# Router scores of an expert layer: which operand stands still in TensorE

### What is the reference?

```python
x = x + _L0_xattn_ref(_layernorm(x), ctx_512, ...)
z = _layernorm(x)                                   # (8, 512, 256)
logits = jnp.einsum('bsd,de->bse', z, router_w) + router_b      # router_w is (256, 8)
top_vals, top_idx = jax.lax.top_k(logits, 2)
gating = softmax(where(chosen, logits, -1e30))
# every token then goes to its two experts, and the outputs are summed by gating
x = x + out
x = x + _L1_xattn_ref(_layernorm(x), ctx_512, ...)
x = x + _L1_ffn_ref(_layernorm(x), ...)
```

### What does the change do?

Eight rounds of 512 tokens take the place of sixteen rounds of 256. The 64 transposes of the tokens stay, gathered by feature half into banks of 512 columns. In the products `rw` (128 x 8) is now stationary and 512 turned tokens move, which gives the scores as 8 rows of 512. ScalarE copies these to SBUF, and 32 transposes (8 x 128 to 128 x 8) put them into the bank where VectorE reads them.

```diff
@@ -1264,7 +1264,8 @@
         slot = sb("slot", [P, TOPK * NT], U32)
         z = sb("z", [P, NT, ZW])
         second_gate = sb("second_gate", [P, NT])
-        zT = sb("zT", [P, 2, 2, KD, P])
+        zT = sb("zT", [P, 2, KD, S])
+        logits_T = sb("logits_T", [E, 2, S])
         logits = sb("logits", [P, NT, E])
         same, cand = sb("same", [P, NT, E]), sb("cand", [P, NT, E])
         top = sb("top", [P, TOPK, NT])
@@ -1280,7 +1281,8 @@
         slot_f = sb("slot_f", [P, TOPK * NT])
         past = sb("past", [P, SLOT_TILES, E - 1])
         tile_f = sb("tile_f", [P, SLOT_TILES])
-        zT_bank = [ctx.enter_context(nc.psum_tensor(f"r_zT_bank{i}", [P, 2, KD, P], F32)) for i in range(2)]
+        zT_bank = [ctx.enter_context(nc.psum_tensor(f"r_zT_bank{i}", [P, S], F32)) for i in range(KD)]
+        logit_T_bank = ctx.enter_context(nc.psum_tensor("r_logit_T_bank", [E, S], F32))
         logit_bank = ctx.enter_context(nc.psum_tensor("r_logit_bank", [P, NT, E], F32))
         rank_bank = ctx.enter_context(nc.psum_tensor("r_rank_bank", [P, TOPK * NT, E], F32))
         count_bank = ctx.enter_context(nc.psum_tensor("r_count_bank", [P, TOPK * NT, E], F32))
@@ -1291,6 +1293,8 @@
         turned = sem("turned")
         zT_ready = sem("zT_ready")
         scored = sem("scored")
+        scores_kept = sem("scores_kept")
+        scores_turned = sem("scores_turned")
         gap_ready = sem("gap")
         gap_exp_ready = sem("gap_exp")
         chosen_ready = sem("chosen")
@@ -1329,7 +1333,7 @@
                                     ALU.add).then_inc(z_ready, 1)
                 chain = Chain(dve, chain_sem)
                 dve.wait_ge(load, 16 * loads)
-                dve.wait_ge(scored, NT // 2)
+                dve.wait_ge(scores_turned, B)
                 chain.then(v.tensor_tensor(logits[:, :, :], logit_bank[:, :, :],
                                            rb[:, :].unsqueeze(1).broadcast_to([P, NT, E]), ALU.add))
                 expert_wide = expert[:, :].unsqueeze(1).broadcast_to([P, NT, E])
@@ -1397,36 +1401,58 @@
 
             @block.scalar
             def _(act):
-                for j in range(NT // 2):
-                    act.wait_ge(turned, j + 1)
-                    reached(act, scored, j - 1)
-                    nc.scalar.activation(zT[:, j % 2, :, :, :], zT_bank[j % 2][:, :, :, :],
-                                         ACT.Copy).then_inc(zT_ready, 1)
+                def keep_scores(b):
+                    act.wait_ge(scored, b + 1)
+                    reached(act, scores_turned, b - 1)
+                    nc.scalar.activation(logits_T[:, b % 2, :], logit_T_bank[:, :],
+                                         ACT.Copy).then_inc(scores_kept, 1)
+
+                for b in range(B):
+                    for k in range(KD):
+                        act.wait_ge(turned, b * KD + k + 1)
+                        reached(act, scored, b - 1)
+                        nc.scalar.activation(zT[:, b % 2, k, :], zT_bank[k][:, :], ACT.Copy).then_inc(zT_ready, 1)
+                    if b > 0:
+                        keep_scores(b - 1)
+                keep_scores(B - 1)
                 act.wait_ge(gap_ready, 1)
                 nc.scalar.activation(gap_exp[:, :], gap[:, :], ACT.Exp).then_inc(gap_exp_ready, 1)
 
             @block.tensor
             def _(pe):
-                def turn(j):
-                    pe.wait_ge(z_ready, 2 * j + 2)
-                    reached(pe, zT_ready, j - 1)
-                    for t in range(2):
-                        for k in range(KD):
-                            last = nc.tensor.transpose(zT_bank[j % 2][:, t, k, :], z[:, 2 * j + t, k * P:(k + 1) * P],
-                                                       ident)
-                    last.then_inc(turned, 1)
+                def turn(b):
+                    pe.wait_ge(z_ready, (b + 1) * TB)
+                    for k in range(KD):
+                        reached(pe, zT_ready, (b - 1) * KD + k + 1)
+                        for t in range(TB):
+                            last = nc.tensor.transpose(zT_bank[k][:, t * P:(t + 1) * P],
+                                                       z[:, b * TB + t, k * P:(k + 1) * P], ident)
+                        last.then_inc(turned, 1)
+
+                def score(b):
+                    pe.wait_ge(zT_ready, (b + 1) * KD)
+                    reached(pe, scores_kept, b)
+                    for k in range(KD):
+                        last = nc.tensor.matmul(logit_T_bank[:, :], rw[:, k, :], zT[:, b % 2, k, :],
+                                                start=k == 0, stop=k == KD - 1)
+                    last.then_inc(scored, 1)
+
+                def turn_scores(b):
+                    pe.wait_ge(scores_kept, b + 1)
+                    for t in range(TB):
+                        last = nc.tensor.transpose(logit_bank[:, b * TB + t, :],
+                                                   logits_T[:, b % 2, t * P:(t + 1) * P], ident[0:E, 0:E])
+                    last.then_inc(scores_turned, 1)
 
                 pe.wait_ge(load, 16 * loads)
                 turn(0)
-                for j in range(NT // 2):
-                    if j + 1 < NT // 2:
-                        turn(j + 1)
-                    pe.wait_ge(zT_ready, j + 1)
-                    for t in range(2):
-                        for k in range(KD):
-                            last = nc.tensor.matmul(logit_bank[:, 2 * j + t, :], zT[:, j % 2, t, k, :], rw[:, k, :],
-                                                    start=k == 0, stop=k == KD - 1)
-                    last.then_inc(scored, 1)
+                for b in range(B):
+                    if b + 1 < B:
+                        turn(b + 1)
+                    score(b)
+                    if b > 0:
+                        turn_scores(b - 1)
+                turn_scores(B - 1)
                 pe.wait_ge(ones_ready, 1)
                 pe.wait_ge(chosen_ready, 1)
                 columns = chosen[:, :, :, :].rearrange("p k t e -> p (k t e)")
```

### What did one profiled run look like?

One profiled execution on the slowest core, in us unless ns is written; L12 is line 12 of the kernel. 1 busy time (PEld: TensorE's weight loads), 2 busy tenths in 40 slices (PEclk: granted clock), 3 DMA queues, 4 the chain that ended last, 5 costly groups with the idle time before them and its releaser, 6 DMA issues. The chain is left out here.

```text
span 2056.4 us, 32834 instructions
## 1 busy us (share of the span) xinstructions
PE 1702.9 (83%) x11268; PEld 1197.8 (58%) x11268; DVE 1520.9 (74%) x2642; ACT 1187.8 (58%) x1774; POOL 788.4 (38%) x609
## 2 busy tenths in 40 slices
PE   2999999999451069999999992699999999579997
PEld 1444444444441069999999992344444444279997
DVE  4788888876537067777777774488888888489996
ACT  2477777767110056677667761277777776356553
POOL 3222322220007656677676663211222220035553
PEclk9699999999655589999999996599999999789998
DMA  5744444463204377777777764544444442200000
GB/s 161 208 120 110 120 121 116 120 177 85 84 17 163 113 242 209 206 207 205 210 211 213 215 169 107 138 120 122 125 114 119 124 116 56 88 6 16 21 21 21
DMA packets 180357, 262.96 MB, mean 128 GB/s; under 512 B 19488, under 2 KB 115232, under 8 KB 180256
## 3 DMA queue, kind: packets, MB, share of 16 engines
q1 hardware_dynamic: 155872, 232.65, 38.4%
q0 software_dynamic: 14304, 18.69, 5.0%
q10 hardware_dynamic: 10080, 10.30, 1.9%
HBM read 168.90 MB, written 92.16 MB: 127 GB/s over the span
## 5 line engine op out<-in xcount | busy, mean ns | idle before, releaser
L547 DVE TENSOR_REDUCE mx_l<-side_bank_l 128x1 f32<-128x512 f32 x1024 | 653.2, 685 | 134.4 <-PE side_bank_l L638 123.3
L473 ACT ACTIVATE probs_l<-s_bank_l 128x1024 f32<-128x1024 f32 x512 | 502.8, 1023 | 125.1 <-PE s_bank_l L629 120.7
L638 PE MATMUL side_bank_l<-ks_l,qs_l 48*128 48x512 f32 x1024 | 388.3, 483 | 26.7 <-DMA ks_l<-rowsK_l 23.1
L638 PEld LDWEIGHTS side_bank_l<-ks_l,qs_l 48*128 48x128 f32 x1024 | 168.9, 191 | 294.5 <-DVE mx_l L547 170.4
L629 PE MATMUL s_bank_l<-qs_l,ks_l 49*128 49x512 f32 x1024 | 271.3, 442 | 5.0 <-DMA qs_l<-mrow_l 3.5
L1594 POOL TENSOR_TENSOR e_w_lo<-e_w_raw,e_w_hi 128x512 fp32r<-128x512 f32 x156 | 240.5, 1555 | 85.5 <-ACT e_w_hi L1640 83.8
L647 PE MATMUL o_bank_l<-probs_l,v_ones_l 128*32 128x512 f32 x2048 | 272.9, 606 | 0.1
L1640 ACT ACTIVATE e_w_hi<-e_w_raw 128x512 fp32r<-128x512 f32 x312 | 193.5, 622 | 60.6 <-DMA e_w_raw<-w_dram 60.6
L1652 ACT ACTIVATE e_h_bank<-e_h_bank,e_b 128x256 f32<-128x256 f32 x312 | 139.2, 446 | 113.6 <-PE e_h_bank L1739 113.6
L1709 DVE CAST e_h_hi<-e_h_bank 128x512 fp32r<-128x512 f32 x156 | 107.1, 687 | 120.9 <-ACT e_h_bank L1652 120.9
L1688 DVE TENSOR_TENSOR e_w_lo<-e_w_raw,e_w_hi 128x512 fp32r<-128x512 f32 x156 | 137.7, 883 | 60.6 <-ACT e_w_hi L1640 60.6
(11 more groups left out here) (235 smaller groups left out, 3577.5 us busy)
## 6 DMA issues: line engine op xcount, KB each, us to landing
e_w_raw<-w_dram SPq DMA_DIRECT2D x78, 1024.0 KB, 7.6
qs_l<-rowsQ_l SPq DMA_DIRECT2D x128, 192.0 KB, 3.5
ks_l<-rowsK_l SPq DMA_DIRECT2D x128, 192.0 KB, 4.4
rowsK_l<-k_hi_l SPq DMA_DIRECT2D x64, 256.0 KB
rowsQ_l<-q_hi_l SPq DMA_DIRECT2D x64, 256.0 KB
z_rows<-nowhere ACTq DMA_DIRECT2D x6, 1677.0 KB, 14.5
e_z<-z_rows SPq DMA_DIRECT2D x39, 258.0 KB, 2.6
rowsK_l<-k_lo_l SPq DMA_DIRECT2D x32, 256.0 KB
```

The source lines that it names most:

```text
L473: nc.scalar.activation(probs[:, kt, 2 * pl:2 * pl + 2, :], s_bank[u % 2][:, :, :], ACT.Exp, scale=SCALE).then_inc(over("E"), 1)
L547: nc.vector.tensor_reduce(mx[:, g, at:at + 1], bank_of["X", (g, j), b][:, :], AX_X, ALU.max).then_inc(over("RX"), 1)
L638: nc.tensor.matmul(bank_for(b, "X", g, j)[:, :], qs[rows_of, 2 * g + pl, t * P:(t + 1) * P], ks[rows_of, 2 * g + pl, :], start=True, stop= ...
```

### How fast was the old version?

| | before |
|---|---|
| time, median of 3 (lowest to highest) | 2057.31 us (2055.37 to 2058.89) |
| profiled execution, own time | 2058.33 us |
| its span on the core | 2056.4 us |
| PE busy | 1702.9 us (83%) |
| PEld (weight loads, overlap PE) | 1197.8 us (58%) |
| DVE busy | 1520.9 us (74%) |
| ACT busy | 1187.8 us (58%) |
| POOL busy | 788.4 us (38%) |
| mean granted TensorE clock | 0.906 |

### What did the forecast say?

The prediction took TensorE to bound the score stage: products unchanged at 27.2 us, plus 6.7 us of small transposes and a tail of some 1.5 us, so 8 to 9 us more, 2066 us, range 2044 to 2070.

### Faster or slower?

The edit saved 0.59% of the run time.

| | before | after |
|---|---|---|
| time, median of 6 runs each (lowest to highest) | 2058.4 us (2055.37 to 2061.75) | 2047.01 us (2042.9 to 2049.15) |
| ratio, 95% interval | | 0.9941 (0.9928 to 0.9955) |
| span of the profiled execution | 2056.4 us | 2045.1 us |
| mean granted clock | 0.906 | 0.913 |

A forecast was written before the change was run, and what follows sets the result against it.

The forecast's parts named there:

- That the stage is bound by TensorE and moves the rest one for one: Score stage, 39.8 us from first transpose to VectorE's first step: TensorE bounds it, and its gain or loss shifts everything behind.
- That the two orders of the products cost the same at the low clock, and that the small transposes come on top: Score stage at 0.50: 128 old passes and 32 new ones each 27.2 us; 32 small transposes add 6.7 us.
- That the clock would stay at 0.50: Score stage: clock stays at 0.50 as in the whole stage before, giving 2066 us; slower held at 0.47.
- The reasons given for a low clock: Score stage: stationary operand fills 8 columns, transposes take 2.5 of each 6 us round, attention's start read 0.50 while busy.
- the stretch in attention: Attention's start: TensorE recorded busy for 4.00 of 4.00 us at a clock of 0.50, counted against a rise.
- The other side: Score stage: long products raise the clock early, about 28 us in all, 11 us less, 2046 us; faster held at 0.40.
- What spoke for the rise beforehand: Kernel before: after four dense passes of 512 columns the clock stood at 1.00, cited for the faster outcome.

### Why was the prediction wrong?

The main cause of the gain is TensorE's clock: the products with 512 moving columns raised it from 0.50 to 1.00 in their first round, and the score stage (from TensorE's first transpose to VectorE's first step on the scores) fell from 39.8 to 28.6 us. The prediction had said 2066 us, 8 to 9 us slower, and the kernel took 2047.01 instead of 2058.4 us, 11.4 us less.

- **That the stage is bound by TensorE and moves the rest one for one**: right. VectorE's first step came 10.7 us earlier, and the end 11.3 us.
- **That the two orders of the products cost the same at the low clock, and that the small transposes come on top**: right in its direction, though no full round of the changed kernel ran at the low clock. At 1.00 the old order ran 512 tokens in 2.56 us, 1.62 of them for the products, seen in the old kernel with four dense products put ahead of the stage. The changed kernel needs 3.17, with 1.81 for the products and 0.34 for four small transposes. The change makes TensorE's work longer and gains anyway.
- **That the clock would stay at 0.50, held "somewhat likelier"**: this is the step that failed. The changed kernel read 0.50 only until 554 us and 1.00 from 555 us to the end of the stage. With the router matrix stationary but rounds of 256 tokens the clock rose too (2050.59 us against 2059.92); with only the turns gathered and the old operand order it read 0.50 throughout (2056.36 us, ratio 0.9985, its stage 40.7 us). So the operand order carried it.
- **The reasons given for a low clock**: none of them held. That the stationary operand fills only 8 columns of the array did not keep the clock down. That turns take a good part of each round did not either: 1.02 of 3.17 us are turns, with the clock at 1.00. And the stretch in attention with TensorE recorded busy 4.00 of 4.00 us at 0.50 was read as dense work that had failed to raise the clock. It was not dense, as the loads below show.
- **The other side**, a clock raised early and a stage of about 28 us, 2046 us, is what happened: 28.6 us and 2047.01. The mechanism had been found and sized, and it was given the smaller chance; the choice between the two clocks is what went wrong, not the sum for the higher one.

In attention's stretch the weight loads of the kernel before start only every 0.60 us up to 73.9 us, because each waits for VectorE. Loads for products of the same 512 columns that have nothing to wait for follow each other at 0.43 us (start us, us, engine line, operation):

```profile
72.12 0.28 PEld L638 LDWEIGHTS side_bank_l<-ks_l,qs_l 48*128 48x128 f32 x1 [0.38 <-DVE mx_l L547]
72.72 0.28 PEld L638 LDWEIGHTS side_bank_l<-ks_l,qs_l 48*128 48x128 f32 x1 [0.32 <-DVE mx_l L547]
...
75.66 0.33 PEld L611 LDWEIGHTS side_bank_l<-zT_hi_l,wq_lo_l 128*128 128x128 f32 x1
76.09 0.33 PEld L609 LDWEIGHTS side_bank_l<-zT_hi_l,wq_hi_l 128*128 128x128 f32 x1
```

The records of "busy" hide such waits, and they don't tell the two clocks apart: before, the score stage was busy 5.00 of 5.00 us at 0.50, and after, 5.00 of 5.00 at 1.00.

The Trainium skill, "TensorE: Matmul & The Clock Gate", section "Part 1: The HAM clock gate (the "warmup" mystery)", says that the throttled state is the default and that activity releases it, with 1.2 and 2.4 GHz as the two levels; the changed trace agrees, 0.50 at the first transpose and 1.00 five microseconds later. The kernel before does not, if activity is what the records call busy: from 555 to 585 us TensorE was busy without a gap in its score stage, at 0.50. The Trainium skill, "Trainium Kernel Development and Optimization", section "Performance Expectations", in its paragraph on reading a trace, calls the matmul's busy time a poor measure of how close a kernel is to roofline because matmuls are pipelined, and names the busy share of the weight loads among the better ones. This case's trace agrees on the first, 5.00 of 5.00 at either clock, and not on the second: the weight loads read 5.00 of 5.00 before, at half the clock.

What spoke for the rise beforehand: the kernel before has, 6 us behind this stage, two float32 products with 512 moving columns, four passes in all, and behind them the clock stood at 1.00, while sixteen rounds of 8-column products just ahead had left it at 0.50. That is the short and the long moving operand side by side in one block, nearer to the new code than attention's stretch. The prediction had this row and weighed it less. It was no sure sign, though: with the router matrix stationary in rounds of 256 tokens, the same four passes, begun at 586.68 us, left the clock at 0.50 (length, busy PE, PEld, DVE, ACT, POOL; granted clock, DMA share, GB/s):

```profile
585.00:590.00 5.00, 3.32 (x4) 1.17 (x4) 1.56 (x5) 0.23 (x1) 0.00 (x0) 0.50 0.00 2
590.00:600.00 10.00, 0.43 (x1) 0.00 (x0) 8.92 (x29) 0.00 (x0) 0.00 (x0) 0.50 0.00 0
```

Open: which trait of the new order carries the clock. It has a long moving operand and a short weight load together. A short load isn't needed for it: in the experts' block of the kernel before, whose products move 256 columns (of type fp32r) behind a load of 128 columns each, the weight load was busy nearly all the time too, and the clock rose from 0.50 to 1.00 and stayed there:

```profile
735.00:740.00 5.00, 5.00 (x30) 5.00 (x29) 2.46 (x4) 3.68 (x8) 1.29 (x1) 0.64 0.94 292
740.00:750.00 10.00, 9.65 (x81) 9.48 (x80) 9.64 (x13) 7.81 (x18) 5.36 (x6) 1.00 0.44 143
```

What the stretches in which the clock rose share, against the old order's products, is a moving operand of 256 or 512 columns instead of 8. That makes it the likelier trait, but no run changed its length alone, so it is not shown.

### What carries over to other kernels?

Where the granted clock reads 0.50 while TensorE looks fully busy, price a reordering at both levels: here the difference between the levels (39.8 us of the old order at 0.50 against an estimated 16 x 1.28 = 20.5 at 1.00, from the 1.28 us of one pair of tiles at that clock) was far larger than the difference between the orders. Small moving operands behind a weight load each, such as a router with 8 outputs, are the place to look; moving the tokens instead bought the clock even with more work, 32 more transposes. A warm-up stretch ahead is no substitute: four dense products put ahead of the old order brought 2053.22 us against 2059.92, and only 3.4 us of that came from the stage, since the old order lost the clock again.

### What did the runs show of the hardware?

- Float32 products with only 8 stationary columns raised the clock from 0.50 to 1.00 in their first round of four passes, after sixteen turns; with the same turns and the old products it stayed at 0.50. Dense products with 128 stationary columns, put ahead of the old order, raised it too, at about 552 us after a start at 545.92.
- The clock can fall under an engine that is never idle by its records. With the clock raised ahead by dense products, the old order's rounds (four turns, then eight passes of 8 columns) ran without a gap in the records from 553.77 us, and the clock went from 1.00 to 0.50 just before 559 us. The Trainium skill, "TensorE: Matmul & The Clock Gate", section "Part 1: The HAM clock gate (the "warmup" mystery)", names idleness as what throttles the clock; here the records show none, PE and PEld both 1.00 of 1.00 us in each stretch from 554 us on.
- The small transposes (8 x 128 to 128 x 8) took 0.34 us for four at 1.00, 0.085 each, less than half of the 0.21 us that the prediction reckoned at 0.50. The tail from the last copy of the scores to VectorE was 1.2 us (577.56 to 578.73).
